# Output biases spread by a TensorE product, and the end of the first half reordered

### What does this kernel compute?

```python
B, L, DM, H, E, HD = (512, 64, 768, 4, 8, 384)
mask = x.sum(-1) != 0
scores = jnp.where(mask, jnp.einsum('bld,d->bl', x, aw), -jnp.inf)
p = jax.nn.softmax(scores, axis=-1)
feature = jnp.einsum('bl,bld->bd', p, x)
g_h = jax.nn.relu(jnp.einsum('bd,hdk->bhk', feature, gW1) + gb1)
g_all = jax.nn.softmax(jnp.einsum('bhk,hke->bhe', g_h, gW2) + gb2, axis=-1)
gate = g_all[jnp.arange(b), D]
h1 = jax.nn.relu((jnp.einsum('bd,edk->ebk', feature, eW1) + eb1[:, None]) * inv1[:, None] + bn1_b[:, None])
h2 = jax.nn.relu((jnp.einsum('ebk,eko->ebo', h1, eW2) + eb2[:, None]) * inv2[:, None] + bn2_b[:, None])
rep = jnp.einsum('be,ebo->bo', gate, h2)
out_all = jnp.einsum('bo,hoc->bhc', rep, hW) + hb
return jax.nn.softmax(out_all[jnp.arange(b), D], axis=-1)
```

### What was edited?

- `gb2` and `hb` are no longer loaded by a transfer that spreads them over 128 partitions. Their 40 numbers are loaded into one row, TensorE multiplies it by a row of ones, and VectorE copies the product in `copy_head_params`.
- The first block's `copy_rows(0)` stands two tiles further ahead in round 9, on both engines.
- The weights are asked for when the second x transfer of round 15 has landed (before: the third), and in round 16 two x transfers go ahead of the wait for the weights (before: none).
- At the end of round 15 the last features are added by halves, the upper one first (`add_last_features`), and VectorE's copy waits for the upper half alone. `place_probs(15)` stands ahead of `split_hi(0)`, and the first tile of round 16 is scored and summed further ahead.
- The first unit is a function of its own, `first_unit`: for the first third its products with the high features come first, and it waits for the low features only after them. Fillers around the transposes go from 6 to 3.

```diff
--- before.py
+++ after.py
@@ -248,6 +248,7 @@
         glogit = rows[:, 0:CHUNK]
         aw_row = h1[0:1, 0:3, :].rearrange("o t n -> o (t n)")
         ones_row = h1[0:1, 3, 0:P]
+        out_bias_row = h1[0:1, 3, P:P + H * (E + 2)]
         gsel = rows[:, CHUNK:CHUNK + CB * H * E].rearrange("p (b h e) -> p b h e", b=CB, h=H)
 
         banks = psum("banks", [P, BANKS, 512])
@@ -290,6 +291,7 @@
         prob_turned = sem("prob_turned")
         pwin_ready = sem("pwin_ready")
         feat_added = sem("feat_added")
+        last_half_added = sem("last_half_added")
 
         rows_a = sem("rows_a")
         rows_b = sem("rows_b")
@@ -349,6 +351,7 @@
         GW2_AT = 2 * P
         HW_AT = GW2_AT + H * HT * E
         D_AT = HW_AT + H * HT * 2
+        BIAS_AT = D_AT + NBLK
         PRM_LOADS = 12
 
         def hidden(head, m):
@@ -364,14 +367,14 @@
         @block.sync
         def _(sp):
             def load_round(r):
-                if r == FIRST_ROUNDS:
-
-                    for u in range(AHEAD):
-                        sp.wait_ge(w_loaded[u], 16)
                 if r >= RING_ROUNDS:
 
                     sp.wait_ge(feat_added, r + 1 - RING_ROUNDS)
                 for j in range(CG):
+                    if (r, j) == (FIRST_ROUNDS, CG // 2):
+
+                        for u in range(AHEAD):
+                            sp.wait_ge(w_loaded[u], 16)
                     rr, jj = divmod(r * CG + j - IN_FLIGHT, CG)
                     if rr >= 0:
                         sp.wait_ge(x_loaded[rr % RING_ROUNDS][jj], x_count(rr))
@@ -404,15 +407,15 @@
             pool.dma_start(D_i.bitcast(I32), D.rearrange("(b p) -> b p", p=P)).then_inc(prm_loaded, 16)
             pool.dma_start(gW2_rows, gW2.rearrange("h (m p) e -> (h m) (p e)", p=P)).then_inc(prm_loaded, 16)
             pool.dma_start(hW_rows, hW.rearrange("h (m p) c -> (h m) (p c)", p=P)).then_inc(prm_loaded, 16)
-            pool.dma_start(gb2_bc[:, :, :], gb2.partition_broadcast(P)).then_inc(prm_loaded, 16)
-            pool.dma_start(hb_bc[:, :, :], hb.partition_broadcast(P)).then_inc(prm_loaded, 16)
+            pool.dma_start(out_bias_row[:, 0:H * E], gb2.rearrange("(o h) e -> o (h e)", o=1)).then_inc(prm_loaded, 16)
+            pool.dma_start(out_bias_row[:, H * E:H * (E + 2)], hb.rearrange("(o h) c -> o (h c)", o=1)).then_inc(prm_loaded, 16)
 
             for u in range(SLOTS):
                 c, kind, q, half = UNITS[u]
                 if u in (0, 2):
 
                     r = FIRST_ROUNDS - 1
-                    pool.wait_ge(x_loaded[r % RING_ROUNDS][CG - 2 if u == 0 else CG - 1], x_count(r))
+                    pool.wait_ge(x_loaded[r % RING_ROUNDS][1 if u == 0 else CG - 1], x_count(r))
                 ks = slice(KU * half, KU * half + KU)
                 if kind == "g":
                     src = gW1_v[q, :, ks, :]
@@ -486,6 +489,12 @@
                 nc.scalar.activation(rows[:, 0:DM // 2], feat_ps[:, 0, 0:DM // 2], ACT.Copy,
                                      scale=norm[:, :]).then_inc(rows_a, 1)
 
+            def copy_last_rows():
+                act.wait_ge(norm_ready, CB)
+                act.wait_ge(feat_added, FIRST_ROUNDS)
+                nc.scalar.activation(rows[:, 0:DM // 2], feat_ps[:, 0, 0:DM // 2], ACT.Copy,
+                                     scale=norm[:, :]).then_inc(rows_a, 1)
+
             def features_hi(b, g):
                 act.wait_ge(feat_turned, 2 * b + g + 1)
                 c, j = divmod(b, CB)
@@ -593,26 +602,26 @@
             for r in range(FIRST_ROUNDS):
 
                 at = 3 if r == FIRST_ROUNDS - 1 else 4
-                sum_rows(r, range(0, at))
+                sum_rows(r, range(0, 3))
+                if r == BLOCK_ROUNDS + 1:
+                    copy_rows(0)
+                sum_rows(r, range(3, at))
                 if r:
                     softmax_exp(r - 1)
                 sum_rows(r, range(at, at + 1))
                 if r:
                     place_probs(r - 1)
-                sum_rows(r, range(at + 1, at + 2))
-                if r == BLOCK_ROUNDS + 1:
-                    copy_rows(0)
-                sum_rows(r, range(at + 2, ROUND_TILES))
+                sum_rows(r, range(at + 1, ROUND_TILES))
                 if r == BLOCK_ROUNDS + 1:
                     for g in range(2):
                         features_hi(0, g)
 
+            sum_rows(FIRST_ROUNDS, to_score(0)[:1])
             softmax_exp(FIRST_ROUNDS - 1)
+            place_probs(FIRST_ROUNDS - 1)
             split_hi(0)
-            place_probs(FIRST_ROUNDS - 1)
             split_hi(1)
-            copy_rows(1)
-            sum_rows(FIRST_ROUNDS, to_score(0)[:1])
+            copy_last_rows()
             for g in range(2):
                 features_hi(1, g)
             sum_rows(FIRST_ROUNDS, to_score(0)[1:])
@@ -714,6 +723,14 @@
                 nc.vector.tensor_scalar(rows[:, DM // 2:DM], feat_ps[:, 1, 0:DM // 2], norm[:, :], None,
                                         ALU.mult).then_inc(rows_b, 1)
 
+            def copy_last_rows():
+                dve.wait_ge(last_half_added, 1)
+                dve.wait_ge(rows_a, CB - 1)
+                nc.vector.reciprocal(norm[:, :], feat_ps[:, 1, DM // 2:DM // 2 + 1]).then_inc(norm_ready, 1)
+                dve.wait_ge(norm_ready, CB)
+                nc.vector.tensor_scalar(rows[:, DM // 2:DM], feat_ps[:, 1, 0:DM // 2], norm[:, :], None,
+                                        ALU.mult).then_inc(rows_b, 1)
+
             def features_lo(b, g):
                 dve.wait_ge(feat_hi_ready, 2 * b + g + 1)
                 c, j = divmod(b, CB)
@@ -859,6 +876,8 @@
                 nc.vector.tensor_copy(gW2_sb[:, :, :],
                                       turn_ps[:, GW2_AT:HW_AT].rearrange("p (e r) -> p r e", e=E))
                 nc.vector.tensor_copy(hW_sb[:, :, :], turn_ps[:, HW_AT:D_AT].rearrange("p (c r) -> p r c", c=2))
+                nc.vector.tensor_copy(gb2_bc[:, :, :], turn_ps[:, BIAS_AT:BIAS_AT + H * E].rearrange("p (h e) -> p h e", h=H))
+                nc.vector.tensor_copy(hb_bc[:, :, :], turn_ps[:, BIAS_AT + H * E:BIAS_AT + H * (E + 2)].rearrange("p (h c) -> p h c", h=H))
                 for h in range(H):
                     nc.vector.tensor_scalar(head_is[:, :, h], turn_ps[:, D_AT:D_AT + NBLK], float(h), None,
                                             ALU.is_equal)
@@ -894,10 +913,9 @@
                 if r == BLOCK_ROUNDS + 2:
                     for g in range(2):
                         features_lo(0, g)
-                score_tiles(r, range(3, 5))
                 if r == BLOCK_ROUNDS + 1:
                     copy_rows(0)
-                score_tiles(r, range(5, ROUND_TILES))
+                score_tiles(r, range(3, ROUND_TILES))
                 if r == BLOCK_ROUNDS + 2:
                     dve.wait_ge(prm_loaded, 16 * PRM_LOADS)
                     nc.vector.tensor_copy(D_f, D_i.bitcast(I32)).then_inc(D_ready, 1)
@@ -906,10 +924,10 @@
             softmax_max(FIRST_ROUNDS - 1)
             copy_head_params()
             set_params()
+            score_tiles(FIRST_ROUNDS, to_score(0)[:1])
             split_lo(0)
+            copy_last_rows()
             split_lo(1)
-            copy_rows(1)
-            score_tiles(FIRST_ROUNDS, to_score(0)[:1])
             for g in range(2):
                 features_lo(1, g)
             score_tiles(FIRST_ROUNDS, to_score(0)[1:])
@@ -1019,6 +1037,23 @@
                 if half == 0:
                     last.then_inc(half_used, 1)
 
+            def first_unit():
+
+                pe.wait_ge(lo_ready, SPLITS[0])
+                pe.wait_ge(feat_hi_ready, 2 * CB - 1)
+                a_hi, a_lo = feat_hi[:, 0, :, :], feat_lo[:, 0, :, :]
+                for m in range(MT):
+                    z = banks[:, bank_of(0, m), 0:CHUNK]
+                    cols = slice(P * m, P * m + P)
+                    for k in range(KU):
+                        nc.tensor.matmul(z, whi[:, split_slot(0), k, cols], a_hi[:, k, :], start=(k == 0), stop=False)
+                        nc.tensor.matmul(z, wlo[:, split_slot(0), k, cols], a_hi[:, k, :], start=False, stop=False)
+                    if m == 0:
+                        pe.wait_ge(feat_ready, 2 * CB - 1)
+                    for k in range(KU):
+                        last = nc.tensor.matmul(z, whi[:, split_slot(0), k, cols], a_lo[:, k, :], start=False, stop=False)
+                last.then_inc(half_used, 1)
+
             def turn_scores(r):
                 pe.wait_ge(mask_ready, r + 1)
                 nc.tensor.transpose(soft_ps[0:ROUND_TILES, 0:P], masked[:, r % 2, :], ident[:, :]).then_inc(scores_turned, 1)
@@ -1052,6 +1087,19 @@
                                                     tile_position=(0, 32 * j))
                 last.then_inc(feat_added, 1)
 
+            def add_last_features(r):
+                pe.wait_ge(pwin_ready, r + 1)
+                for half in (1, 0):
+                    for i in range(2):
```

(29 more changed lines are left out.)

### Where does the old version spend its time?

One profiled execution on the slowest core, in us unless ns is written; L12 is line 12 of the kernel. 1 busy time (PEld: TensorE's weight loads), 2 busy tenths in 40 slices (PEclk: granted clock), 3 DMA queues, 4 the chain that ended last, 5 costly groups with the idle time before them and its releaser, 6 DMA issues.

```text
span 581.2 us, 10792 instructions
## 1 busy us (share of the span) xinstructions
PE 515.4 (89%) x3978; PEld 406.9 (70%) x3978; DVE 480.3 (83%) x919; ACT 459.4 (79%) x960; POOL 88.4 (15%) x130
## 2 busy tenths in 40 slices
PE   2477646868899999999999999999999999999995
PEld 0111112235887888878888888889889998999895
DVE  8799988998998897979999999665477686768674
ACT  7799989897999888988999899655566666666662
POOL 4000000002113020211121211112212222222200
PEclk9866778599999999999999999999999999999999
DMA  8999999998999999999999973545546756565620
GB/s 336 353 400 402 401 395 400 400 390 337 408 390 395 388 390 393 390 393 389 356 337 370 378 262 122 172 144 164 167 139 186 209 165 197 167 207 169 192 82 0
DMA packets 51910, 167.63 MB, mean 288 GB/s; under 512 B 4613, under 2 KB 4741, under 8 KB 51858
## 3 DMA queue, kind: packets, MB, share of 16 engines
q1 hardware_dynamic: 35344, 100.68, 45.1%
q0 software_dynamic: 16512, 66.27, 34.7%
q10 hardware_dynamic: 2, 0.00, 0.0%
HBM read 166.93 MB, written 0.00 MB: 287 GB/s over the span
## 4 chain that ended last, share of the span: by engine, by line
PE 53%; DVE 14%; issue 5%; ACT 2%; DVEq 0%; ACTq 0%
PE banks L969 9%; PE banks L959 9%; PE banks L961 9%; PE banks L960 9%; DVE prod_out L689 6%; PE banks L968 5%; PE banks L1046 4%; DVE wlo L677 4%; PE banks L1015 3%; PE banks L966 2%; PE banks L967 1%; DVE h L780 1%; DVE h_hi L767 1%; ACT copy_out L463 1%; PE banks L1105 1%
## 5 line engine op out<-in xcount | busy, mean ns | idle before, releaser
L689 DVE CUSTOM_DVE_ANT_0 prod_out<-xring,aw_bc 128x768 bf16<-128x768 f32 x256 | 233.1, 948 | 8.1 <-DMA xring<-in_r_x_dram 5.3
L463 ACT ACTIVATE copy_out<-xring 128x768 bf16<-128x768 f32 x256 | 212.7, 832 | 9.0 <-DMA xring<-in_r_x_dram 8.3
L677 DVE TENSOR_TENSOR wlo<-wraw,whi 128x1152 fp32r<-128x1152 f32 x106 | 142.6, 1352 | 31.5 <-ACT whi L448 31.3
L448 ACT ACTIVATE whi<-wraw 128x1152 fp32r<-128x1152 f32 x106 | 122.8, 1159 | 48.9 <-PE banks L961 27.5
L959 PE MATMUL banks<-feat,whi 128*128 128x256 f32 x432 | 124.5, 288 | 2.7 <-ACT h L507 1.5
L961 PE MATMUL banks<-feat,wlo 128*128 128x256 f32 x432 | 122.2, 283 | 0.0
L960 PE MATMUL banks<-feat,whi 128*128 128x256 f32 x432 | 122.2, 283 | 0.0
L1046 PE MATMUL banks<-xring,pwin 128*32 128x384 f32 (+1 forms) x1024 | 110.2, 568 | 8.8 <-ACT pwin L481 8.8
L428 POOL DMA_DIRECT2D wraw<-in_L_rec_eW_dram x90 | 68.3, 759 | 246.5 <-DVE wlo L677 240.8
L969 PE MATMUL banks<-feat,whi 128*128 128x512 f32 x240 | 86.4, 396 | 0.0
L959 PEld LDWEIGHTS banks<-feat,whi 128*128 128x128 f32 x432 | 82.8, 192 | 3.4 <-ACT h L507 1.7
(11 more groups left out here) (123 smaller groups left out, 569.6 us busy)
## 6 DMA issues: line engine op xcount, KB each, us to landing
xring<-in_r_x_dram SPq DMA_DIRECT2D x128, 768.0 KB, 8.3
wraw<-in_L_rec_eW_dram POOLq DMA_DIRECT2D x90, 576.0 KB, 5.0
wraw<-in_L_rec_gW_dram POOLq DMA_DIRECT2D x16, 576.0 KB, 4.7
w2raw<-in_L_rec_eW_dram POOLq DMA_DIRECT2D x6, 576.0 KB, 7.8
w2raw<-in_L_rec_gW_dram POOLq DMA_DIRECT2D x1, 48.0 KB, 5.5
h<-in_L_rec_eb_dram POOLq DMA_DIRECT2D x1, 24.0 KB, 4.9
h<-in_L_rec_bn_g_dram POOLq DMA_DIRECT2D x1, 24.0 KB, 4.8
h<-in_L_rec_bn_b_dram POOLq DMA_DIRECT2D x1, 24.0 KB, 5.0
```

The source lines that it names most:

```text
L448: nc.scalar.activation(whi[:, split_slot(u), :, :], wraw[:, raw_slot(u), :, :], ACT.Copy).then_inc(hi_ready, 1)
L463: nc.scalar.activation(copy_out[:, t % 2, :], x_in[:, r % RING_ROUNDS, j, i, :], ACT.Copy, accum_out=rowsum[:, r % 2, t:t + 1]).then_inc(s ...
L677: nc.vector.tensor_tensor(wlo[:, split_slot(u), :, :], wraw[:, raw_slot(u), :, :], whi[:, split_slot(u), :, :].bitcast(F32), ALU.subtract) ...
L689: nc.vector.tensor_tensor_reduce(out=prod_out[:, t % 2, :], in0=x_in[:, r % RING_ROUNDS, j, i, :], in1=aw_bc[:, :], scale=1.0, scalar=0.0, ...
```

### How long did it take before?

| | us |
|---|---|
| time, median of 3 (lowest, highest) | 583.9 (581.83, 584.65) |
| profiled execution: its time | 582.95 |
| profiled execution: span | 581.2 |
| PE busy | 515.4 |
| DVE busy | 480.3 |
| ACT busy | 459.4 |
| moved by the hardware queue (x) | 100.68 MB |
| all read | 166.93 MB |

### Did it help?

The kernel now needs 0.6% less time.

| | before | after |
|---|---|---|
| median of 6 runs (lowest, highest) | 584.02 (581.83, 586.47) | 580.35 (579.4, 581.9) |
| profiled execution: time | 582.95 | 579.66 |
| profiled execution: span | 581.2 | 577.9 |

The ratio is 0.994, with a 95% interval from 0.9922 to 0.9958: 3.7 us less.

What follows compares the result with a forecast made beforehand. Transfers bound it from 20 to about 345 us, but TensorE is busy almost without a gap from the first weight product. Terms of 1.4, 1.0 to 1.5 and perhaps 0.2 us: about 3 of 583.9, so 580.9 us (578.8 to 583.7).

Steps and rivals of the forecast that it cites:

- The transfers: Around 129.9 to 134.2 us: a hole of about 1 MB; sooner weights and two x loads let past save 1.0 to 1.5 us.
- The start of the first weight product: End of the first half: sooner placing and copies, and a product needing high parts only, make 1.4 us.
- The biases: Near 14 to 20 us: the bias as a product removes small scattered packets, perhaps 0.2 us.
- The sooner copy of the first block: The first block's copy, in round 9: said to be off the path, with no gain counted.
- The rival: Before the last softmax: shared transfers make x(16)'s tile late, ScalarE delays softmax 3 us or more, 585 us; no separate chance.

### Why the forecast time was right, and what of its sum was not

I forecast 580.9 us, 3 us less: 1.4 us from a sooner start of the first weight product, 1.0 to 1.5 us from a hole in the transfers, 0.2 us from the biases. Measured were 580.35 us, 3.7 us less than 584.02. The time was right in part by luck, as the terms below show.

**The main cause.** The order of the loads. Before, the first weights were asked for when the third x transfer of the last round had landed, at 131.31 us, and the next x loads waited for those weights. By then little was left to move: the transfers fell from 400 to between 43 and 309 GB/s from 129.9 to 134.2 us. The change asks one x transfer sooner (128.30 us in the changed kernel) and lets two x loads pass, and 13.50 instead of 12.63 MB are moved from 118 to 152 us. This part alone, on the kernel before, took 579.99 us against 582.66, ratio 0.9961 (0.9949 to 0.9973). All of the change but this part, with the first tile of round 16 put back behind the copies as well, took 582.39 us, ratio 0.9996 (0.9984 to 1.0007). The chain behind it is in the traces: x tiles of round 16 late, ScalarE held by them in its program order (1.7 us before, 4.8 us with the rest of the change but the old order of loads, none with the new order of loads alone, from 140 to 152 us), and behind ScalarE the features and the gate tiles that TensorE waits for. Which of the two edits to the loads counts was not run apart. The traces point at the x loads let past: from 129.0 to 132.5 us x rose from 0.68 to 1.29 MB, the weights from nothing to 0.09 MB.

**The transfers (forecast 1.0 to 1.5 us).** A hole of about 1 MB, 2.5 us, that makes ScalarE and then TensorE wait: that was right, but the size was too small and the place only partly right. The loads alone gave 0.39% of 582.66 us, 2.3 us (1.6 to 3.0 by the interval), nearly the whole hole. I had looked for the gain behind the first product only, in TensorE's wait of 1.5 us for its gate tile. With the loads alone that wait did go (0.3 us was left), and from the first product to the end 433.8 us went by instead of 435.1: 1.3 us. The rest came before that product; 0.5 us of it lies between the last masking and the product (8.37 us instead of 8.83), where ScalarE had waited 0.52 us for x (at 144.12 us) and now did not. In the whole change, where the first product comes sooner still, the wait stayed at 0.8 and 0.5 us, nothing was gained behind the product (435.2 us), and the gain shows in the product's start: ScalarE found the x tiles behind it in place.

**The start of the first weight product (forecast 1.4 us).** The pieces were sized well, but as a term of the time no run shows this one. From the last masking to the first product the kernel before took 8.83 us, with the new order of loads alone 8.37, and with the engines' new order at the end of the half added to it 7.11: 1.3 us for the reordering. In the change it took 8.46, as ScalarE then waited 1.50 us for the tile that now precedes the softmax. But with the old order of loads the rest of the change gave nothing: the first product was 1.8 us sooner than before and the time 0.04% less (from 0.16% less to 0.07% more). The engines that came sooner only waited longer for x. On top of the new order of loads, the reordered end gave a ratio of 0.9958 against 0.9961: 0.2 us, with an uncertainty of about 1 us, as the two are from different sessions. So it is likely that the sum came out near the measured time because one term was too large and the other too small.

**The biases (forecast 0.2 us).** Nothing measured: 582.42 us against 582.27, ratio 1.0004 (0.9991 to 1.0017). In the profile of before, the transfers fell to 22 GB/s for a slice near 18.7 us, and the scores of round 1 were masked at 25.0 us, while with the biases changed it was 23.2. The profiles of three more kernels that kept the two spreading loads had 23.3, 24.1 and 24.2 us, and four without them 23.05 to 23.17: the loads delayed the stream, by an amount that differs from one execution to the next. Of the 1.8 us of this one pair, 0.2 was left six rounds later. The Trainium skill, "DMA: Bandwidth & Descriptors", Specifications, gives 512 bytes as the least transfer for full rate; those two loads gave each partition 128 and 32 bytes. The trace agrees that they cost the transfers something: from 12 to 24 us the software queue took 7.0% to 16.2% of the transfer engines' time for 0.20 MB in four kernels with them, and 5.9% to 6.0% for 0.18 MB in four without. It had no effect on the end.

**The sooner copy of the first block (forecast: off the path).** Right for the time, 582.49 against 582.27 us, ratio 0.9999 (0.9986 to 1.0011), though it did act: from the masking of round 9 to that of round 10 it was 9.55 us with the copy sooner and 10.08 before. The last masking of the first half came at 134.2 to 134.7 us in the four kernels with the sooner copy, and at 135.8 to 137.2 us in the four without. That lead ended as 4.0 us of ScalarE waiting for x from 140 to 152 us.

**The rival (the tile of x that now precedes the last softmax lands late, ScalarE holds the softmax back by 3 us or more, 585 us).** The tile was late, and ScalarE's wait of 1.50 us for it did put the softmax off, by 1.4 us and not 3. It cost no measurable time: with ScalarE's sum of that tile put behind the softmax, the kernel took 579.54 us, ratio 0.9956 to before, against 0.994 (0.9922 to 0.9958) for the change in another session. There TensorE waited 1.0 us for VectorE's copy instead.

**What stays open.** Whether the reordering adds something once the loads are in their new order. The loads alone had 0.9961, the loads with the reordered end 0.9958 and the whole change 0.994; the three intervals overlap, and the sessions differ (medians of before 582.27 to 584.02 us). The profiled spans are 578.7, 578.2 and 577.9 us, one execution each, while executions of the changed kernel alone spread from 577.6 to 580.1 us. The whole change beside the loads alone, in one session, would settle it. It is also open how much each of the two edits to the loads gives.

### What carries over to other kernels?

Where a second stream of loads is started on the landing of the first one's last pieces, look at the bytes moved in fine slices around that point. Here the first bytes of the new load moved 1.2 us after it was asked for, when the first stream had all but run dry; in the changed kernel, with that stream still full, it was 3.0 us. So ask for it while the first stream still has pieces in flight, and above all don't let the first stream's next pieces wait for the second. A lead of the engines ahead of such a hole was worth nothing here, so mend the hole first. And one pair of profiles can show 3 us of lead at a milestone that is worth no time; run the parts alone before naming the cause.

### What did the runs show that I had not expected?

- The milestones of the first half move by 1 to 3 us between kernels that take the same time: the last masking of the first half was at 137.24 us before and at 134.24 us with the first block's copy alone put sooner, at 582.27 and 582.49 us.
- A hole costs more than the wait for one landing. In the kernel before, the transfers were already falling at 129.9 us, the weights were asked for at 131.31 us, their first packets moved from 132.5 us on, and the rate was back at 428 GB/s only from 134.2 us. The Trainium skill, "DMA: Bandwidth & Descriptors", "Anatomy of one DMA — SWDGE (gpsimd) path", puts about 2 us of fixed cost on each transfer from the software path, most of it the wait for the last write to be confirmed. The trace shows 1.2 us between asking and the first packets of the weights, ahead of any confirmation, and no run here shows how the 2 us divide. The fourth x transfer, which is of the hardware queue, was seen as landed at 133.24 us; from 132.5 us on one packet of that queue had moved.
- With the new order of loads the transfers still dip a little later, to 309 and 287 GB/s at 138.4 to 140.1 us in the changed kernel, and ScalarE and VectorE did not wait for x there.
